# Sixteen of 128 decays from a PSUM ring into one SBUF row

### What does this kernel compute?

```python
proj = xi @ xp_w.T + xp_b
dt = softplus(proj[..., :DI_] + dt_b)
A = -exp(A_log)                       # per channel and state index
def step(h, t):
    dA = exp(dt * A)                  # the "decay"
    h = h * dA + dt * B * x           # the "drive" is dt * B * x
    y = einsum('bhpn,bhn->bhp', h, C)
```

### What was edited?

A list EXTRA holds 16 steps: step c + 2 for each slot c that has a SiLU, softplus or GELU with its table load (besides slot 0). ScalarE makes the decay of such a step at the head of its slot, before the small operations, into one SBUF row, `extra_decay`; it waits there until the scan that read the previous of the sixteen is done. The other 112 decays take the three PSUM banks in turn, counted among themselves. A scan reads its decay from where it was put. EXTRA is the steps 8, 18, 21, 34, 37, 50, 53, 66, 69, 72, 82, 85, 98, 101, 111 and 124.

```diff
+BLOCKS = ('conv_gelu', 'ffn_gelu', 'silu', 'softplus')
+
+EXTRA = [u * P_DIM + s + LEAD_DECAY for u, s in CORE_SLOTS if (u, s) > (0, 0) and u * P_DIM + s + LEAD_DECAY < UNITS * P_DIM
+         and any(name in BLOCKS or (name, v) == ("softplus", 1) for name, v in PLAN.get((u, s), []))]
+BANKED = [c for c in range(UNITS * P_DIM) if c not in EXTRA]
...
+        extra_decay = sb("extra_decay", [128, SEQ])
+
+        def decay_of(c):
+
+            return extra_decay[:, :] if c in EXTRA else decay[BANKED.index(c) % RD][:, :]
...
-                v_.tensor_tensor_scan(state[c % RS], decay[c % RD][:, :], driven, 0.0,
+                v_.tensor_tensor_scan(state[c % RS], decay_of(c), driven, 0.0,
                                       ALU.mult, ALU.add).then_inc(s_state, 1)
...
-                if c >= RD:
-                    ac.wait_ge(s_state, c - RD + 1)
-                act(decay[c % RD][:, :], dt_rep[k % RP], ACT.Exp, scale=neg_A[:, v // BATCH, p:p + 1]).then_inc(s_decay, 1)
+                if c in EXTRA:
+                    n = EXTRA.index(c)
+                    if n:
+                        ac.wait_ge(s_state, EXTRA[n - 1] + 1)
+                else:
+                    n = BANKED.index(c)
+                    if n >= RD:
+                        ac.wait_ge(s_state, BANKED[n - RD] + 1)
+                act(decay_of(c), dt_rep[k % RP], ACT.Exp, scale=neg_A[:, v // BATCH, p:p + 1]).then_inc(s_decay, 1)
...
             for u, s in CORE_SLOTS:
+                if 0 <= u < UNITS and u * P_DIM + s + LEAD_DECAY in EXTRA:
+                    decay_step(u * P_DIM + s + LEAD_DECAY)
                 for name, v in PLAN.get((u, s), []):
                     small(name, v)
...
-                    if c + LEAD_DECAY < UNITS * P_DIM:
+                    if c + LEAD_DECAY < UNITS * P_DIM and c + LEAD_DECAY not in EXTRA:
                         decay_step(c + LEAD_DECAY)
```

### What does the profiler show before the change?

How to read it: one execution, slowest core, us unless ns; L and a number is a source line. 1 busy time by engine, 2 the same in 40 slices (tenths; PEclk the granted TensorE clock), 3 DMA queues, 4 the chain that set the end, 5 groups by cost and what they waited for, 6 DMA issues and landing times. The chain is left out here.

```text
span 377.3 us, 3921 instructions
## 1 busy us (share of the span) xinstructions
PE 313.7 (83%) x972; PEld 89.8 (24%) x972; DVE 342.3 (91%) x456; ACT 313.4 (83%) x422; POOL 226.4 (60%) x192
## 2 busy tenths in 40 slices
PE   1978449796999999999899899849795897798974
PEld 0532123221322322222222212202221222223221
DVE  3899999999988979999999999978999896997865
ACT  5799997999999585996996987998977969697541
POOL 5100000001110578799999999999899999899420
PEclk9999959999899999999999999989999999999999
DMA  7500000000046247374273293472382463100001
GB/s 245 167 3 0 0 1 0 0 2 0 1 100 151 65 71 206 77 155 125 57 180 106 57 217 79 74 209 56 61 212 63 81 172 82 43 1 0 14 6 23
DMA packets 16790, 29.83 MB, mean 79 GB/s; under 512 B 3264, under 2 KB 3264, under 8 KB 16768
## 3 DMA queue, kind: packets, MB, share of 16 engines
q1 hardware_dynamic: 16768, 29.58, 32.1%
HBM read 3.88 MB, written 0.52 MB: 12 GB/s over the span
## 5 line engine op out<-in xcount | busy, mean ns | idle before, releaser
L1054 DVE TENSOR_TENSOR_SCAN turn<-bank,turn 128x512 f32<-128x512 f32 x128 | 153.1, 1208 | 10.7 <-ACT bank L1313 10.6
L1313 ACT ACTIVATE bank<-xd,neg_A 128x512 f32<-128x512 f32 x112 | 74.5, 682 | 14.1 <-DVE turn L1054 13.6
L1435 POOL TENSOR_TENSOR env<-turn,env 128x512 f32<-128x512 f32 x61 | 76.2, 1270 | 7.4 <-DVE turn L1054 4.7
L818 PE MATMUL bank<-env,amps 128*64 128x512 f32 x128 | 58.4, 607 | 5.1 <-DVE amps L951 4.9
L1381 POOL TENSOR_TENSOR xn<-hot,first_split 64x512 f32<-64x512 f32 x4 | 5.5, 1362 | 82.4 <-ACT first_split L1201 82.4
L1028 DVE TENSOR_TENSOR turn<-bank,amps 128x512 f32<-128x512 f32 x79 | 52.5, 664 | 0.5 <-PE bank L779 0.5
L1435 POOL TENSOR_TENSOR turn<-turn,amps 128x512 f32<-128x512 f32 x32 | 40.3, 1270 | 18.9 <-DVE turn L1054 16.7
L1165 ACT ACTIVATE env<-xd,neg_half 128x512 f32<-128x512 f32 x64 | 40.8, 711 | 2.6 <-PE bank L818 2.5
L1435 POOL TENSOR_TENSOR turn<-turn,env 128x512 f32<-128x512 f32 x32 | 40.1, 1271 | 1.8 <-DVE turn L1054 1.0
L806 PE MATMUL bank<-env,const_sb 128*32 128x512 f32 x128 | 34.1, 612 | 4.1 <-POOL env L1435 3.5
L806 PE MATMUL bank<-turn,const_sb 128*32 128x512 f32 x128 | 32.7, 602 | 4.2 <-POOL turn L1435 4.2
(11 more groups left out here) (207 smaller groups left out, 481.9 us busy)
## 6 DMA issues: line engine op xcount, KB each, us to landing
env<-hid SPq DMA_DIRECT2D x96, 64.0 KB, 2.0
xd<-turn SPq DMA_DIRECT2D x24, 256.0 KB, 4.6
amps<-turn SPq DMA_DIRECT2D x24, 256.0 KB, 4.6
amps<-hid SPq DMA_DIRECT2D x32, 64.0 KB, 2.3
first_rest<-turn SPq DMA_DIRECT2D x8, 256.0 KB, 4.7
amps<-first_rest SPq DMA_DIRECT2D x4, 256.0 KB, 4.8
xd<-first_rest SPq DMA_DIRECT2D x4, 256.0 KB, 4.8
ids_sb<-ids SPq DMA_DIRECT2D x1, 768.0 KB, 6.5
```

The costliest lines, as they stand in the source:

```text
L818: last = mm(field_ps[b % 2][0:D, :], amps[:, j, s, :], env[:, j % RE, s, :], start=t == 0 and s == 0, stop=t == ST - 1 and s == SCALES - 1)
L1054: v_.tensor_tensor_scan(state[c % RS], decay[c % RD][:, :], driven, 0.0, ALU.mult, ALU.add).then_inc(s_state, 1)
L1313: act(decay[c % RD][:, :], dt_rep[k % RP], ACT.Exp, scale=neg_A[:, v // BATCH, p:p + 1]).then_inc(s_decay, 1)
L1435: tt(hc[c % RH], state[c % RS], c_rep[k % RW], ALU.mult).then_inc(s_hc, 1)
```

### How long did it take before?

| what | value |
|---|---|
| median of 3 runs (lowest, highest) | 381.74 us (381.11, 382.49) |
| profiled execution: time, span | 379.2 us, 377.3 us |
| VectorE busy in the span | 342.3 us (91%) |
| TensorE busy | 313.7 us (83%) |
| ScalarE busy | 313.4 us (83%) |
| GpSimd busy | 226.4 us (60%) |
| mean granted TensorE clock | 0.977 |

### What was expected?

VectorE and GpSimd were taken to bound the kernel together. A 10.6 us loss on GpSimd less about 4 us of gain made it some 6.5 us slower: 388 us, with 377 to 396 us for 8 in 10.

### Faster or slower?

The kernel now needs 5.0% more time.

The changed kernel takes 401.13 us (median of 4 runs, 400.42 to 405.74) where the kernel before takes 381.84 us: a ratio of 1.0505, with a 95% interval of 1.0442 to 1.0569, or 19.3 us longer. The profiled execution took 401.35 us with a span of 399.5 us. The first scan starts at 126.0 us (124.5 before), the last one at 374.6 us (352.5 before), so the stretch of the scans has grown from 228.0 to 248.6 us, by 20.6 us.

What follows compares the result with a forecast made beforehand.

Steps and rivals of the forecast that it cites:

- The direction and its reason: Sixteen scans reading both inputs from SBUF beside a busy GpSimd make the kernel slower, some 6.5 us; chance of slower 0.63.
- the size of the collision: Sixteen scans of 1.208 us beside GpSimd's SBUF reads: about 55% of each lost, costing GpSimd 10.6 us.
- Whole exclusion: Alternative at the sixteen scans: each keeps GpSimd out whole, costing 19.3 us, kernel at 397 us; no separate chance given.
- The sample: GpSimd's multiplication at 109.75 us: 1.44 us against 1.27, 0.17 us lost for 0.31 us of overlap with a VectorE multiplication.
- the wrong engine: GpSimd, busy 29.64 and 29.55 of 30 us from 180 to 240 us, bounds with VectorE and bears the 10.6 us.
- The gain of some 4 us: At the end: most of VectorE's 10.6 us of decay waits go; GpSimd, which waited 4.7 us for scans, uses little.

### Why was the prediction wrong?

The main cause is the place of the sixteen decays. A VectorE scan with both inputs in SBUF and a GpSimd multiplication that reads SBUF took turns, so each of the sixteen scans waited for GpSimd: 2.28 us each on average in place of 1.21, 17.1 us in all, in a kernel that became 19.3 us longer (401.13 against 381.84 us). With the place alone changed and the old order kept, the kernel took 400.41 us against the 380.16 us of the kernel before beside it; with the old order and the sixteen scans reading PSUM again it took 380.21 us, against 381.44 us beside it.

**The direction and its reason** were as predicted: slower, because the sixteen scans now take both inputs from SBUF beside a GpSimd that is seldom idle. How much that costs, which engine pays, and what the new order gains were not. The forecast was 388 us, within 377 to 396 us.

**The step that failed is the size of the collision.** The prediction took 55% of a scan as lost, 10.6 us in all, from one overlap of 0.31 us beside which a GpSimd operation took 0.17 us longer. Whole exclusion, which it priced at 19.3 us, is what the runs show. With GpSimd's multiplications of the state by C cut to 64 columns, two meetings can be seen by themselves: once the scan took 2.21 us and GpSimd 1.27, once the scan 1.21 and GpSimd 2.42. From the first start to the last end the pairs took 2.35 and 2.42 us, where the two instructions one behind the other would take 2.48. The sample itself can be read so. That GpSimd multiplication ended 1.13 us after the VectorE multiplication beside it had ended, and the GpSimd multiplications that waited for a scan in the changed kernel ended 1.06 or 1.07 us after it, of 1.27 us when not held up. So by estimate from these times (1.27 less 1.13 and less 1.06) some 0.14 to 0.21 us of such a multiplication pass beside the other engine even in a whole exclusion, and an overlap of 0.31 us is too short to tell this from a share. That the price of 19.3 us equals the measured loss is partly luck: it was counted on GpSimd, while the scans lost 17.1 us and the new order changed other waits. The Trainium skill ("SBUF — State Buffer", section "Who interferes with whom") says that a VectorE instruction with two SBUF inputs contends with a GpSimd instruction that reads SBUF, that the shared ports are an exclusive lock, and that issue order decides who blocks. The two meetings agree that one waits out the other; which of them was issued first they do not tell, since GpSimd's start is noted some 0.15 us ahead both times.

**The prediction also charged the wrong engine.** It held that GpSimd bound the kernel together with VectorE, because GpSimd was busy 29.6 of 30 us, and counted the loss on GpSimd. But cutting GpSimd's multiplications of the state by C to an eighth of their columns left the kernel before at 381.64 us against 380.16, and of the 10.7 us that its scans stood idle 10.6 were for decays, none that the trace shows for GpSimd. So GpSimd was full because it followed the scans closely, not because they waited for it. The loss is VectorE's own waiting: its busy time grew by 17.2 us (342.3 to 359.5), and time blocked inside an instruction counts as busy.

**The gain of some 4 us did not come.** The prediction let most of the 10.6 us of waits for decays go. They stayed at 10.4 us, and even with the sixteen scans back on PSUM they were 11.6 us, and that kernel took 388.28 us, 8 us longer than the one with the old order and PSUM inputs (380.21 us). In that one's trace 6.4 of the 10.8 us of waits stood ahead of the sixteen scans:

```profile
L1070 DVE TENSOR_TENSOR_SCAN turn<-bank,turn 128x512 f32<-128x512 f32 x128 | 153.2, 1210 | 10.8 <-ACT extra_decay L1329 6.4
```

The new order removed these 6.4 us, but the other scans' waits grew from 4.4 to 11.6 us. A decay put ahead of a softplus delays that softplus. In the trace of the kernel with the new order and PSUM inputs, the timeline of TensorE and the windows around it (busy us by engine, then granted clock) show one place where that goes on:

```profile
161.91 1.12 PE L791 MATMUL bank<-hid,const_sb 128*128 128x512 f32 x2
165.13 1.77 PE L664 MATMUL bank<-env,w_sb 128*128 128x512 f32 x2 [2.09 <-ACT turn L1238]
166.83 1.93 PE L812 MATMUL bank<-env,skip 128*32 128x512 f32 x8
```

```profile
161.00:165.00 4.00, 2.04 (x7) 0.37 (x6) 4.00 (x6) 3.71 (x5) 3.70 (x4) 1.00 0.14 35
165.00:168.50 3.50, 3.37 (x10) 0.68 (x12) 3.50 (x5) 3.47 (x6) 3.00 (x3) 0.57 0.59 97
168.50:172.00 3.50, 3.50 (x16) 0.79 (x10) 3.50 (x6) 2.17 (x5) 3.50 (x4) 0.94 0.88 228
```

The same place in the kernel before:

```profile
161.02 1.12 PE L652 MATMUL bank<-env,w_sb 128*128 128x512 f32 x2 [1.23 <-ACT turn L1221]
...
161.00:164.00 3.00, 2.98 (x15) 0.77 (x16) 3.00 (x5) 2.99 (x4) 2.21 (x3) 1.00 0.55 91
```

TensorE waits 2.09 us for the late softplus (1.23 us before), and the granted clock of the next 3.5 us is 0.57, near the lower of its two levels, where it was 1.00 before; the same pair of matmuls takes 1.77 us in place of 1.12. ScalarE then waits for TensorE, and the decays behind that wait are late:

```profile
168.77 0.69 ACT L1336 ACTIVATE bank<-xd,neg_A 128x512 f32<-128x512 f32 x1
170.78 0.68 ACT L1263 ACTIVATE env<-bank,out_bc 64x512 f32<-64x512 f32 x1 [1.32 <-PE bank L664]
...
177.87 2.34 DVE L1071 TENSOR_TENSOR_SCAN turn<-bank,turn 128x512 f32<-128x512 f32 x2 [1.85 <-ACT bank L1336]
```

TensorE's waits for the softplus add up to 6.9 us before, 11.3 us in that kernel and 17.4 us in the changed one. So waits ahead of the sixteen scans were traded for waits further down. That this chain makes all of the 8 us wasn't tried by itself.

**What stays open.** The two parts do not add up: the order alone costs 8 us, the place alone 20, both 19.3. Part of that can be read off the traces. From the first scan to the last the new order lengthened VectorE's idle time whether the sixteen scans read PSUM (14.6 to 20.1 us) or SBUF (13.3 to 18.2 us), but with SBUF the sixteen also took 2.7 us less under it (36.5 against 39.2 us). Why they lose less then wasn't tried. Nor is it shown why the changed kernel with GpSimd's multiplications cut was no faster (400.82 against 401.13 us), though its sixteen scans took 4.9 us less (31.6 against 36.5 us). Nor is all of the order's 8 us found in the scans: from the first scan's start to the last one's it is 5.7 us (233.7 against 228.0), and in the profiled execution the first scan began 2.5 us later, as it also did, by 2.8 us, in the kernel before with GpSimd's multiplications cut, which has the old order.

### What carries over to other kernels?

Before an operand of VectorE moves from PSUM to SBUF, count the SBUF inputs that the instruction then has: with two, beside a busy GpSimd, price a whole exclusion on both engines, not a share of it. An engine that is busy 99% of a stretch need not limit it; cutting its work and timing the rest tells. Making one operation earlier on an engine that runs in order makes all behind it later, so look for who waits for those.

### What did the runs show of the hardware that was not expected?

- A blocked scan can sit out several GpSimd operations in a row: 5.36 us for one of 1.21 us, until GpSimd had nothing more in hand.
- GpSimd seems to be kept out as long in its turn, by what one place shows. In the stretch before the scans, which the change does not touch, one GpSimd multiplication of 128x512 took 5.28 us in the changed kernel's profiled execution and 1.61 us in that of before; VectorE meanwhile ran on without a pause, and only then did one of its operations take 1.50 us in place of 0.48. The timeline of the changed kernel, VectorE and then GpSimd, and last GpSimd in the kernel before:

```profile
96.58 0.48 DVE L1071 TENSOR_SCALAR xd<-pos_sb,center 128x512 f32<-128x512 f32 x1
...
99.40 1.22 DVE L1096 TENSOR_SCALAR turn<-turn 128x2048 int32<-128x2048 int32 x1
100.54 2.29 DVE L1076 TENSOR_TENSOR env<-env,turn 128x2048 f32<-128x2048 f32 x1
102.74 1.50 DVE L1071 TENSOR_SCALAR xd<-pos_sb,center 128x512 f32<-128x512 f32 x1
...
98.68 5.28 POOL L1409 TENSOR_TENSOR first_rest<-first_rest,loc 128x512 f32<-128x512 f32 x1 [8.06 <-ACT first_rest L1233]
...
97.15 1.61 POOL L1389 TENSOR_TENSOR first_rest<-first_rest,loc 128x512 f32<-128x512 f32 x1 [11.20 <-ACT first_rest L1221]
```

- TensorE's granted clock fell after an idle time of 2.09 us and did not after one of 1.23 us at the same place. The length alone does not decide it: in the changed kernel the clock stayed at 1.00 through and after an idle time of 2.30 us that ended at 196.19 us.
